# Repeated-row loads and four-batch outlier quantisation in a two-layer attention and feed-forward kernel

## The chip, the cores and the metric

One core of a Trainium2 chip runs one program. The metric is device time in microseconds, median of the runs shown. In what follows PE is TensorE, DVE VectorE, ACT ScalarE, POOL GpSimd, and SP SyncE, which issues the plain DMAs here.

## The reference, cut to what matters

x is 8 batches of 128 rows by 512 columns. Layer 0 adds attention, then a feed-forward part with quantised operands; layer 1 adds attention, then a linear layer with 4-bit weights.

```python
# layer-0 feed-forward (BLK = 16, SELECT = 128, I = 1376)
def _fp8_block_qdq(v):                      # per block of 16 columns
    s = max(max|v| / 448, 1e-8);  return fp8_e4m3(v / s) * s
def _quant_act(x2d, reorder_index, select_num):
    g = max(max|x2d| / (448 * 6), 1e-8)
    xr = (x2d / g)[:, reorder_index];  n = width - select_num
    normal = _fp8_block_qdq(xr[:, :n]);  outl = xr[:, n:]
    q1 = _fp8_block_qdq(outl);  q2 = _fp8_block_qdq(outl - q1)
    return concat([normal, q1, q2]), g
h = silu(A @ Wg.T * g) * (A @ Wu.T * g)
y = _quant_act(h, ri_mid, 128) @ Wd.T * gm
# layer-1 linear layer
scale_eff = scale.astype(f32) * where(mask, 1.0, 0.5)      # per 32 columns of a weight row
w = (q - 8.0) * scale_eff                                  # q: 4-bit values
```

The last 128 columns are the outlier columns. Their two quantised parts q1 and q2 meet the same weight columns, so the kernel adds q1 + q2 and keeps 1376 columns.

## The kernel before, in words

The program is a sequence of blocks with a barrier of all engines after each. Inside a block every engine has its own written order, and engines meet by semaphores. Three blocks of the layer-0 feed-forward part matter here; a "row" is one of the 8 batches, b, with buffers that alternate by u = b % 2.

**Stage G, `ffn0_gather_x` (L1010).** For each row DVE normalises x (`normalize`, L1084), PE turns it, ACT takes the high half (`hi`), DVE the low half (`lo`, L1089), PE multiplies by a selection matrix, ACT copies the product to H (L1075), and DVE takes the maximum of each block of 16 (`row_maxima`, L1094). Woven into DVE's order is the unpacking of the layer-1 weights: 4-bit values (L1106, L1115), then at b = 0 a scaling of the mask bytes (L1117) that waits for all scale and mask loads, at b = 1 a product with the scales (L1119), then one slice of weights per row (L1101). SP issues 16 scale loads (L1029) and 16 mask loads (L1030), each of one DRAM row spread over 16 partitions, then stores the slices to DRAM.

**Stage up, `ffn0_up` (L1154).** For each row DVE scales and quantises the 512 columns (`quantize`), PE turns them (`turn`, L1175), multiplies by the gate and up weights, and DVE forms h in H (L1246) and its block maxima hb (L1249). The stage ends in `whole_scale`: the maximum over everything, through PE, to the scalars g.

**Stage D, `ffn0_down` (L1261).** DVE first makes block scales: `block_scales` (L1146: two scalings, a reciprocal of the scale, another scaling) for row 0, and, after `enter(0)`, for rows 1 to 7. Then, for row b: `enter(b)` divides the 1376 columns by their scales (L1439) and takes the exponent bits (L1442); ACT makes rounding steps of them (`step`, L1380); `leave(b)` rounds by an addition and a subtraction (L1468, L1469), scales back (L1470, `normal_ready`), and then goes through eleven 128-wide instructions for the outlier columns: rest, block maximum, scale, reciprocal, rounding, sum (L1472 to L1479, `a_ready`). DVE's order is `leave(b+1)`, `enter(b+2)`, `add(b-1)`, where `add` (L1489) adds the finished product to X and takes its statistics. PE turns the quantised row in three parts (L1323), ACT takes high halves (L1400) and, after a subtraction on PE, low halves (L1405); PE multiplies part by part, with the last part of row b - 1 inside row b. ACT's order matters:

```python
hi(b, u, 0); hi(b, u, 1)
if b == 0: step(1, 1)
lo(b, u, 0); lo(b, u, 1); hi(b, u, 2)
if more >= 2: step(b + 2, u)
lo(b, u, 2)
```

`rows_loop` runs a body for b = 0, in a hardware loop for the middle rows, and unrolled for the last ones. `Chain` makes each instruction of a DVE chain wait for the one before. The weights of D are turned and split by PE and ACT while DVE starts.

Of the kernel before, what the change touches and what calls it, by code (L numbers as in the profile page):

```python
# [749 lines left out]
def ffn0_prepare_weights(nc, t, sem, ps, ident, mv, rstd, minus_half, w_down, work, pick, W, minus, packed):  # L750
# [4 lines left out]
    with ExitStack() as here:  # L755
# [10 lines left out]
        bm, sc, rs = (sb("p_" + n, [P, NV, NB]) for n in ("bm", "sc", "rs"))  # L766
# [27 lines left out]
        with nc.Block() as block:  # L794
# [170 lines left out]
            @block.vector  # L965
            def _(dve):
                dve.tensor_scalar(rstd[:], mv[:, :, 1:2], EPS, None, ALU.add).then_inc(S["eps_added"], 1)
                dve.tensor_scalar(minus[:], ident[:], -1.0, None, ALU.mult).then_inc(S["minus_ready"], 1)
                dve.wait_ge(S["ri_loaded"], 16)
                dve.wait_ge(S["pid_ready"], 1)  # L970
                dve.tensor_copy(rif[:], ri[:]).then_inc(S["as_float"], 1)
                dve.tensor_copy(pidf[:], pid[:]).then_inc(S["as_float"], 1)
                dve.wait_ge(S["as_float"], 2)

                for k in range(KC):
                    dve.tensor_scalar(pick[:, k], rif[:], pidf[:, k:k + 1], None, ALU.is_equal).then_inc(S["pick_ready"], 1)
# [25 lines left out]

                for s in range(len(units) + 1):
                    if s < len(units) and is_up(s):
                        split_lo(s)
                    if s >= 1:
                        scale_down(s - 1)


def ffn0_gather_x(nc, t, sem, ps, ident, X, mv, rstd, pick, H, xb, g, packed, w_ffn1, w_ffn1_stored):  # L1010

    with ExitStack() as here:
        sb = sb_in_stack(nc, here)
# [10 lines left out]
        with nc.Block() as block:  # L1024
            @block.sync
            def _(sp):
                for i in range(NB1):
                    p = slice(i * 16 % P, i * 16 % P + 16)
                    sp.dma_start(s16[p, i * 16 // P], t["scale"][i].partition_broadcast(16)).then_inc(S["scales_loaded"], 16)  # L1029
                    sp.dma_start(v8[p, i * 16 // P], t["var_mask"][i].partition_broadcast(16)).then_inc(S["scales_loaded"], 16)  # L1030
                for k in range(KC):
                    sp.wait_ge(S["unpacked"], k + 1)
                    sp.dma_start(w_ffn1[k], H[:, k, D:2 * D]).then_inc(w_ffn1_stored, 16)
                sp.wait_ge(w_ffn1_stored, 16 * KC)

            @block.tensor
            def _(pe):
                def turn(b, u):
                    pe.wait_ge(S["xh_ready"], b + 1)

                    pe.wait_ge(S["xt_lo"], b)
                    for k in range(KC):
                        last = pe.transpose(psA(u)[:, k * P:(k + 1) * P], xh[:, u, k * P:(k + 1) * P], ident[:])
                    last.then_inc(S["xt_psum"], 1)
# [36 lines left out]
            def _(dve):  # L1081
                def normalize(b, u):

                    dve.tensor_scalar(xh[:, u], X[:, b], mv[:, b, 0:1], rstd[:, b], ALU.subtract, ALU.mult)\  # L1084
                       .then_inc(S["xh_ready"], 1)
# [22 lines left out]
                for b in range(B):  # L1108
# [45 lines left out]
def ffn0_up(nc, sem, ps, ident, W, H, hb, xb, g):  # L1154

    with ExitStack() as here:
# [5 lines left out]
        names = "max_part max_turned max_whole scale_link a_ready at_psum at_hi at_lo gate_psum up_psum tanh_ready u_ready h_ready hb_ready"  # L1162
# [4 lines left out]
        with nc.Block() as block:  # L1167
# [54 lines left out]
            def _(dve):  # L1222
# [13 lines left out]
                def body(dve, b, u, more):  # L1236
# [5 lines left out]
                    if more:  # L1242
# [7 lines left out]
                       .then_inc(S["hb_ready"], 1)  # L1250

# [9 lines left out]
def ffn0_down(nc, sem, ps, ident, w_down, X, stats, mv, H, hb, g, minus):  # L1261

    MT = len(IT)
    with ExitStack() as here:
        sb = sb_in_stack(nc, here)
        W = [sb(f"Wd{s}", [P, MT, D], F32R) for s in "hl"]
        nsc, inv = sb("d_nsc", [P, B, I0 // BLK]), sb("d_inv", [P, B, I0 // BLK])
        wT = sb("wdT", [P, KC, I0])
        V, E, R, A = sb("d_V", [P, 2, I0]), sb("d_E", [P, I0]), sb("d_R", [P, SELECT]), sb("d_A", [P, 2, MT * P])

        E = [E[:], H[:, 0]]
        bm = sb("d_bm", [P, 3, SELECT // BLK])
# [13 lines left out]
        N = I0 - SELECT  # L1286
        OFFSET = FP8_STEP * FP8_LEAST_NORMAL
        with nc.Block() as block:
# [140 lines left out]
            def _(dve):  # L1429
                rounding = Chain(dve, sem("d_rounding"))  # L1430

                def enter(b, u):
# [6 lines left out]
                    dve.tensor_tensor(blocks(V[:, u]), blocks(H[:, b]), bcast(inv[:, b], BLK), ALU.mult)\  # L1439
# [5 lines left out]
                def leave(b, u):  # L1445

                    link = rounding
                    link.row(b)
                    v, a, o = V[:, u], A[:, u, 0:I0], slice(N, I0)
# [27 lines left out]
                    quantize_fp8(dve, link, v[:, o], E[u][:, o])
                    link(dve.tensor_tensor(blocks(v[:, o]), blocks(v[:, o]), bcast(bm[:, 1], BLK), ALU.mult))
                    dve.tensor_tensor(a[:, o], a[:, o], v[:, o], ALU.add).then_inc(S["a_ready"], 1)  # L1479

                def body(dve, b, u, more):
# [4 lines left out]
                    if not isinstance(b, int) or b >= 1:  # L1486
                        add(b - 1, 1 - u)
# [25 lines left out]
def layer0_ffn(nc, t, sem, ps, ident, X, stats, mv, rstd, minus_half, w_down, w_ffn1, w_ffn1_stored):  # L1513

    with ExitStack() as here:
        sb = sb_in_stack(nc, here)
        H = sb("H", [P, B, I0])
        minus = sb("minus", [P, P], F32R)
        xb, hb, g = sb("xb", [P, B, D // BLK]), sb("hb", [P, B, I0 // BLK]), sb("g", [P, 6])
        with ExitStack() as weights:  # L1520
            sbw = sb_in_stack(nc, weights)
            W = [[sbw(f"W{n}{s}", [P, KC, I0], F32R) for s in "hl"] for n in ("gate", "up")]
            with ExitStack() as reordering:
# [712 lines left out]
```

## Time and profile before

| | us |
|---|---|
| median of 3 runs (lowest, highest) | 1334.96 (1331.77, 1335.21) |
| profiled execution, its own time | 1334.58 |
| its span, first to last instruction | 1332.7 |

Over the span PE is busy 90%, DVE 75%, ACT 47%, POOL 24%; the mean granted TensorE clock is 0.95 of full speed. The page's slices of the span show PE at 9 tenths from the second half on, and several slices below that in the first half, where the granted clock dips as well; the three stages lie between 342 and 649 us. A busy PE is not PE at its peak, since the ends of matmuls are modelled.

### The profile page before, as it was taken

Reading aid. Unit: us, or ns where it says so; the run is one execution under the profiler, and the core shown is the slowest. Engines: PE = TensorE matmul, PEld = TensorE weight load, DVE = VectorE, ACT = ScalarE, POOL = GpSimd, SP = SyncE. Lnnn points to the kernel's source line nnn. Section 1 sums busy time; section 2 is a strip of 40 time slices with the busy share of each in tenths; the row PEclk is TensorE's granted clock in tenths of the full one; section 3 lists DMA queues with packets and bytes.
Section 4 is the critical chain, followed back from the end, with each engine's and each line's share of the span. In section 5 each row is a group of like instructions: output and inputs, shape, how many; then the busy total and the mean of one; then the engine's idle time right before and its main releaser. Section 6 shows DMA issues by size and latency. Waiting matters only on the chain.

```text
span 1332.7 us, 19950 instructions
## 1 busy us (share of the span) xinstructions
PE 1194.6 (90%) x7254; PEld 1041.8 (78%) x7254; DVE 1002.4 (75%) x1876; ACT 628.7 (47%) x1130; POOL 321.3 (24%) x284
## 2 busy tenths in 40 slices
PE   6699997678559996889689999999999999999988
PEld 6588886566448885567579999999999999999877
DVE  4676765688376886899468788787878878787885
ACT  5477774355211111533345556555555646555541
POOL 2566563665100000000311112121111212111132
PEclk9799999799679998899789999999999999999999
DMA  5000000443000002000201101010111101011001
GB/s 205 1 1 0 0 0 1 141 131 93 20 24 1 0 0 72 14 0 0 84 24 41 40 26 55 13 44 25 40 41 32 49 14 43 25 40 33 25 9 56
DMA packets 23952, 48.74 MB, mean 37 GB/s; under 512 B 3248, under 2 KB 6192, under 8 KB 23872
## 3 DMA queue, kind: packets, MB, share of 16 engines
q1 hardware_dynamic: 21280, 39.22, 9.3%
q0 software_dynamic: 2592, 8.46, 2.3%
q8 instruction: 50, 0.82, 0.3%
q14 instruction: 30, 0.25, 0.1%
HBM read 41.70 MB, written 5.96 MB: 36 GB/s over the span
## 4 chain that ended last, share of the span: by engine, by line
PE 47%; DVE 3%; ACT 1%; DMA 0%; issue 0%; SPq 0%; DVEq 0%
PE ps L31 15%; PE ps L32 15%; PE ps L33 15%; PE ps L1828 2%; PE ps L1764 1%; DMA raw_in<-in_Wqkv 0%; DVE stats L2092 0%; DVE X L2039 0%; DVE E L2128 0%; DVE T L1997 0%; DVE Pl L2138 0%; DVE T L2008 0%; DVE XTl L2059 0%; PE ps L1839 0%; DVE xh L2054 0%
## 5 line engine op out<-in xcount | busy, mean ns | idle before, releaser
L2013 DVE TENSOR_TENSOR QT1l<-T,QT1h 128x512 fp32r<-128x512 f32 x64 | 96.6, 1509 | 1.2 <-ACT QT1h L1914 1.2
L550 POOL TENSOR_TENSOR PTl<-PT,PTh 128x512 fp32r<-128x512 f32 x64 | 82.4, 1289 | 61.8 <-ACT PTh L478 61.8
L1983 ACT ACTIVATE ATh<-ps 128x512 fp32r<-128x512 f32 x64 | 38.4, 599 | 100.1 <-PE ps L1828 100.1
L1908 ACT ACTIVATE SW<-ps 64x512 f32<-64x512 f32 x128 | 75.9, 593 | 17.1 <-DVE T L1997 14.5
L1960 ACT ACTIVATE E<-ps 128x512 f32<-128x512 f32 x64 | 38.3, 598 | 94.8 <-PE ps L33 94.8
L1651 POOL TENSOR_TENSOR Wi0l<-stage,Wi0h 128x768 fp32r<-128x768 f32 (+1 forms) x18 | 31.1, 1732 | 204.8 <-ACT Wi0h L1646 204.8
L1651 POOL TENSOR_TENSOR Wi1l<-stage,Wi1h 128x768 fp32r<-128x768 f32 x16 | 29.4, 1837 | 203.7 <-ACT Wi1h L1646 203.7
L31 PE MATMUL ps<-XTh,Wi0h 128*128 128x256 f32 x256 | 75.9, 296 | 0.0
L31 PE MATMUL ps<-XTh,Wi1h 128*128 128x256 f32 x256 | 75.1, 293 | 0.0
L1914 ACT ACTIVATE QT1h<-T 128x512 fp32r<-128x512 f32 x64 | 40.4, 631 | 73.5 <-DVE T L2008 73.5
L32 PE MATMUL ps<-XTl,Wi0h 128*128 128x256 f32 x256 | 73.0, 285 | 0.0
L33 PE MATMUL ps<-XTh,Wi0l 128*128 128x256 f32 x256 | 72.8, 285 | 0.0
L32 PE MATMUL ps<-XTl,Wi1h 128*128 128x256 f32 x256 | 72.5, 283 | 0.0
L33 PE MATMUL ps<-XTh,Wi1l 128*128 128x256 f32 x256 | 72.4, 283 | 0.0
L33 PE MATMUL ps<-V1h,Pl 128*128 128x130 f32 x256 | 70.8, 277 | 0.0
L32 PE MATMUL ps<-V1l,Ph 128*128 128x130 f32 x256 | 70.8, 277 | 0.0
L31 PE MATMUL ps<-V1h,Ph 128*128 128x130 f32 x256 | 67.8, 265 | 3.1 <-DVE XTl L2059 1.6
L598 DVE TENSOR_REDUCE mx<-ps 128x4 f32<-128x512 f32 x64 | 43.8, 685 | 28.4 <-PE ps L367 28.2
L2138 DVE TENSOR_TENSOR Pl<-E,Ph 128x512 fp32r<-128x512 f32 x64 | 45.8, 715 | 24.5 <-ACT Ph L1967 24.4
L2163 DVE TENSOR_TENSOR ATl<-ps,ATh 128x512 fp32r<-128x512 f32 x64 | 43.9, 686 | 25.4 <-ACT ATh L1983 25.4
L31 PE MATMUL ps<-Wo11h,ATh 128*128 128x512 f32 x128 | 55.5, 433 | 0.0
L31 PE MATMUL ps<-Wo10h,ATh 128*128 128x512 f32 x128 | 55.0, 430 | 0.0
(352 smaller groups left out, 4234.6 us busy)
## 6 DMA issues: line engine op xcount, KB each, us to landing
stage<-in_Wqkv SPq DMA_DIRECT2D x30, 384.0 KB, 3.2
stage<-in_Wo SPq DMA_DIRECT2D x28, 256.0 KB, 3.0
ctx_in<-in_ctx SPq DMA_DIRECT2D x8, 256.0 KB, 6.1
X<-in_x SPq DMA_DIRECT2D x1, 2048.0 KB, 11.2
w_down_quantized<-H SPq DMA_DIRECT2D x8, 256.0 KB, 2.0
wdT<-w_down_quantized SPq DMA_DIRECT2D x2, 1024.0 KB, 6.3
out_x<-X SPq DMA_DIRECT2D x8, 256.0 KB, 2.0
wq_in<-in_L_xattn_Wq SPq DMA_DIRECT2D x1, 1024.0 KB, 13.4
```

What stands on the lines that cost most here:

```text
L31: pe.matmul(out, ah, bh, start=start, stop=False)
L32: pe.matmul(out, ah, bl, start=False, stop=False)
L33: return pe.matmul(out, al, bh, start=False, stop=stop)
L550: pool.tensor_tensor(by_group(PTs[1], g), by_head(PT[:, g % 2]), by_group(PTs[0], g).bitcast(F32), ALU.subtract).then_inc(pt_lo, 1)
L598: dve.tensor_reduce(mx[:, g % 2], s, AX.X, ALU.max).then_inc(mx_ready, 1)
L1651: pool.tensor_tensor(lo, src, hi.bitcast(F32), ALU.subtract).then_inc(S["w_lo"], 1)
L1908: act.activation(SW[to * HF:(to + 1) * HF], psQ(half)[(1 - to) * HF:(2 - to) * HF], ACT.Copy)\
L1914: act.activation(QT[0][:, slot(pp, half)], T[:], ACT.Copy).then_inc(S["q_hi"], 1)
L1983: act.activation(AT[0][:, u], psA.rearrange("p (j n) -> p j n", j=J1), ACT.Copy).then_inc(S["at_hi"], 1)
L2013: dve.tensor_tensor(QT[1][:, at], T[:], QT[0][:, at].bitcast(F32), ALU.subtract)\
L2138: dve.tensor_tensor(Pl[:], E[:], Ph[:].bitcast(F32), ALU.subtract).then_inc(S["p_lo"], 1)
L2163: dve.tensor_tensor(AT[1][:, u], psA.rearrange("p (j n) -> p j n", j=J1), AT[0][:, u].bitcast(F32), ALU.subtract).then_inc(S["at_lo"], 1)
```

## The change

In G, four loads (two halves, mask and scale), each of 8 DRAM rows with every row repeated for 16 partitions, replace the 32; the normalised x and the mask bytes lie in spare columns of H. In up, DVE takes the reciprocals of the block maxima after each row's hb. In D, the inverse scales come from these reciprocals in one instruction, min(448 / max, g⁻¹ / 1e-8), and the scales of all rows in two; `enter` and `leave` work on the 1248 normal columns; the outlier columns of four rows go through 512-wide instructions together, half 0 ahead of `leave(0)`, half 1 in three pieces in the bodies of b = 0, 1, 2; the finished outliers replace the raw ones in H (RO) and `leave` copies them. DVE's rows in D are unrolled.

```diff
@@ ffn0_prepare_weights
-        ri, rif, pid, pidf = sb("ri", [P, D], I32), sb("rif", [P, D]), sb("pid", [P, KC], I32), sb("pidf", [P, KC])
+        ri, pid, pidf = sb("ri", [P, D], I32), sb("pid", [P, KC], I32), sb("pidf", [P, KC])
+        rif = ri[:].bitcast(F32)
+        bm = maxima[:, 0:NV]
@@ ffn0_gather_x
-        xh = sb("g_xh", [P, 2, D])
+        xh = [H[:, KC * u:KC * u + KC, 2 * D:2 * D + P] for u in range(2)]
-        v8 = sb("v8", [P, 2, D], mybir.dt.uint8)
+        v8 = H[:, KC + 3, D:D + D // 2].bitcast(mybir.dt.uint8).rearrange("p (h n) -> p h n", h=2)
-                for i in range(NB1):
-                    p = slice(i * 16 % P, i * 16 % P + 16)
-                    sp.dma_start(s16[p, i * 16 // P], t["scale"][i].partition_broadcast(16)).then_inc(S["scales_loaded"], 16)
-                    sp.dma_start(v8[p, i * 16 // P], t["var_mask"][i].partition_broadcast(16)).then_inc(S["scales_loaded"], 16)
+                for h in range(2):
+                    b = slice(h * NB1 // 2, (h + 1) * NB1 // 2)
+                    each = lambda x: x[b].unsqueeze(1).broadcast_to([NB1 // 2, P // (NB1 // 2), D])
+                    sp.dma_start(v8[:, h], each(t["var_mask"])).then_inc(S["scales_loaded"], 16)
+                    sp.dma_start(s16[:, h], each(t["scale"])).then_inc(S["scales_loaded"], 16)
-                        dve.wait_ge(S["scales_loaded"], 16 * 2 * NB1)
+                        dve.wait_ge(S["scales_loaded"], 16 * 4)
@@ ffn0_up, behind the block maxima of row b
+                    dve.wait_ge(S["hb_ready"], b + 1)
+                    dve.reciprocal(rhb[:, b], hb[:, b]).then_inc(S["rhb_ready"], 1)
@@ ffn0_down
-        nsc, inv = sb("d_nsc", [P, B, I0 // BLK]), sb("d_inv", [P, B, I0 // BLK])
+        nsc, inv = hb, rhb
+        VO, EO, AO = (sb("d_" + n, [P, HALF, SELECT]) for n in ("VO", "EO", "AO"))
+        RO = H[:, :, N:I0]
-                    link(dve.scalar_tensor_tensor(R[:], H[:, b, o], g[:, 1:2], a[:, o], ALU.mult, ALU.subtract))
...
-                    dve.tensor_tensor(a[:, o], a[:, o], v[:, o], ALU.add).then_inc(S["a_ready"], 1)
+                    dve.tensor_copy(a[:, N:I0], RO[:, b]).then_inc(S["a_ready"], 1)
+                def outliers_rounded(half):
+                    link, r, c = outlier, slice(half * HALF, (half + 1) * HALF), slice(N // BLK, I0 // BLK)
+                    link(dve.tensor_tensor(by_block(VO[:]), by_block(RO[:, r]), bcast(inv[:, r, c], BLK), ALU.mult))
+                    quantize_fp8(dve, link, flat(VO[:]), flat(EO[:]))
+                def outliers_left(half):
+                    link(dve.tensor_tensor(by_block(AO[:]), by_block(VO[:]), bcast(nsc[:, r, c], BLK), ALU.mult))
+                    link(dve.scalar_tensor_tensor(RO[:, r], RO[:, r], g[:, 1:2], AO[:], ALU.mult, ALU.add))
+                    link(dve.tensor_reduce(bm[:, 0], by_block(RO[:, r]), AX.X, ALU.max, apply_absolute_value=True))
+                    link(dve.tensor_scalar(bm[:, 1], bm[:, 0], 1.0 / FP8_MAX, LEAST, ALU.mult, ALU.max))
+                    link(dve.reciprocal(bm[:, 2], bm[:, 1]))
+                def outliers_left_rounded(half):
+                    link(dve.tensor_tensor(by_block(VO[:]), by_block(RO[:, r]), bcast(bm[:, 2], BLK), ALU.mult))
+                    quantize_fp8(dve, link, flat(VO[:]), flat(EO[:]))
+                    link(dve.tensor_tensor(by_block(VO[:]), by_block(VO[:]), bcast(bm[:, 1], BLK), ALU.mult))
+                    link(dve.tensor_tensor(RO[:, r], VO[:], AO[:], ALU.subtract))
                 def body(dve, b, u, more):
                     if more:
                         leave(b + 1, 1 - u)
                     if more >= 2:
                         enter(b + 2, u)
+                    if b == 0:
+                        outliers_rounded(1)
+                    if b == 1:
+                        outliers_left(1)
+                    if b == 2:
+                        outliers_left_rounded(1)
-                scales(slice(0, 1))
+                link(dve.tensor_scalar(most[:], g[:, 1:2], 1.0 / LEAST, None, ALU.mult))
+                link(dve.tensor_scalar(inv[:], rhb[:], FP8_MAX, most[:], ALU.mult, ALU.min))
                 enter(0, 0)
-                scales(slice(1, B))
+                link(dve.tensor_scalar(nsc[:], hb[:], g[:, 1:2], 1.0 / FP8_MAX, ALU.mult, ALU.mult))
+                link(dve.tensor_scalar(nsc[:], nsc[:], LEAST, -1.0, ALU.max, ALU.mult))
+                outliers_rounded(0)
+                outliers_left(0)
+                outliers_left_rounded(0)
                 leave(0, 0)
                 enter(1, 1)
-                rows_loop(body, last=3)(dve)
+                for b in range(B):
+                    body(dve, b, b % 2, B - 1 - b)
```

## Rows read from the trace of the kernel before

**Rows 1.** Stretches G, D: us; busy PE, PEld, DVE, ACT, POOL; granted clock; DMA; GB/s.
```profile
342.60:381.80 39.20, 24.88 (x97) 18.91 (x97) 21.32 (x38) 9.32 (x16) 0.00 (x0) 0.76 0.12 37
...
525.20:649.40 124.20, 99.30 (x431) 76.77 (x431) 100.66 (x168) 45.58 (x78) 0.18 (x2) 0.90 0.07 23
```

**Rows 2.** Timeline of DVE in G: start us, us, line; in brackets idle time before.
```profile
358.63 0.69 DVE L1117 TENSOR_SCALAR H<-v 128x1024 f32<-128x1024 uint8 x1 [10.94 <-DMA v<-in_var_mask]
359.36 0.69 DVE L1094 TENSOR_REDUCE xb<-ps 128x32 f32<-128x512 f32 x1
...
362.27 0.69 DVE L1094 TENSOR_REDUCE xb<-ps 128x32 f32<-128x512 f32 x1
...
366.45 0.69 DVE L1094 TENSOR_REDUCE xb<-ps 128x32 f32<-128x512 f32 x1 [1.76 <-ACT H L1075]
...
378.64 0.69 DVE L1094 TENSOR_REDUCE xb<-ps 128x32 f32<-128x512 f32 x1 [1.04 <-ACT H L1075]
```

**Rows 3.** Timeline of SP's queue in G: first and last of 32 loads.
```profile
342.67 0.33 SPq L1029 DMA_DIRECT2D H<-in_scale  x1
...
356.93 0.42 SPq L1030 DMA_DIRECT2D v<-in_var_mask  x1
```

**Rows 4.** Timeline of ACT in G: the first copy to H.
```profile
349.74 0.60 ACT L1075 ACTIVATE H<-ps 128x512 f32<-128x512 f32 x1 [3.82 <-PE ps L1055]
```

**Rows 5.** Waits of PE in D: us in total, times, longest.
```profile
PE ps L31 <- ACT d_ATl L1405: 14.8, 12, 3.1
```

**Rows 6.** Timeline of ACT in D: `step(2)`.
```profile
558.35 1.44 ACT L1380 ACTIVATE d_E<-d_E,d_least 128x1376 f32<-128x1376 f32 x1 [9.28 <-DVE d_E L1442]
```

**Rows 7.** Timeline of PE in D: first product, rows 1 and 7.
```profile
548.35 0.77 PE L31 MATMUL ps<-Wdh,d_ATh 128*128 128x512 f32 x1 [3.08 <-ACT d_ATl L1405]
...
556.91 1.04 PE L1323 MATMUL ps<-ident,d_A 128*128 128x128 f32 x8
...
633.18 1.04 PE L1323 MATMUL ps<-ident,d_A 128*128 128x128 f32 x8
...
642.94 0.39 PE L33 MATMUL ps<-Wdh,d_ATl 128*128 128x512 f32 x1
```

**Rows 8.** DMA issues by form: KB each, median us from issue to landing.
```profile
wq_in<-in_L_xattn_Wq SPq DMA_DIRECT2D x1, 1024.0 KB, 13.4
...
w_ffn_unpacked<-H SPq DMA_DIRECT2D x4, 256.0 KB, 2.0
```

**Rows 9.** Groups of DVE instructions by form in D: busy us, mean ns of one.
```profile
L1150 DVE RECIPROCAL d_inv<-d_nsc 128x602 f32<-128x602 f32 x1 | 3.9, 3917 | 0.0
L1442 DVE TENSOR_SCALAR d_E<-d_V 128x1376 int32<-128x1376 int32 x4 | 3.5, 878 | 0.1
...
L1150 DVE RECIPROCAL d_inv<-d_nsc 128x86 f32<-128x86 f32 x1 | 0.7, 691 | 0.0
...
L1148 DVE TENSOR_SCALAR d_nsc<-hb,g 128x602 f32<-128x602 f32 x1 | 0.5, 529 | 0.0
```

**Rows 10.** Timeline of up, DVE and PE: end of a quantisation, and its turning.
```profile
438.06 0.29 DVE L718 TENSOR_TENSOR u_A<-u_A,u_V 128x128 f32<-128x128 f32 x1
...
439.23 0.60 PE L1175 MATMUL ps<-ident,u_A 128*128 128x128 f32 x4
```

**Rows 11.** Timeline of DVE at the start of up: a 512-wide rounding.
```profile
383.02 0.69 DVE L724 TENSOR_TENSOR u_V<-H,u_inv 128x512 f32<-128x512 f32 x1
...
386.12 0.56 DVE L726 TENSOR_TENSOR u_A<-u_V,u_sc 128x384 f32<-128x384 f32 x1
```

**Rows 12.** Timeline of DVE in D: outliers of row 0, and the last addition.
```profile
540.44 0.35 DVE L1472 SCALAR_TENSOR_TENSOR d_R<-H,g,d_A 128x128 f32<-128x128 f32 x1
...
543.74 1.59 DVE L1439 TENSOR_TENSOR d_V<-H,d_inv 128x1376 f32<-128x1376 f32 x1
...
645.48 0.75 DVE L1491 SCALAR_TENSOR_TENSOR X<-ps,g,X 128x512 f32<-128x512 f32 x1 [7.64 <-PE ps L33]
```

**Rows 13.** One line of layer 1: ns min/median/max, first and last start.
```profile
L1997 DVE TENSOR_TENSOR T<-ps,rope_q x64: 673/680/692, 665.7 to 1277.1; 128x512 f32<-128x512 f32 x64
```

More of the change, by code:

```diff
@@ L747, in need, with ffn0_prepare_weights @@
         eng.wait_ge(sem, value)
-def ffn0_prepare_weights(nc, t, sem, ps, ident, mv, rstd, minus_half, w_down, work, pick, W, minus, packed):
+def ffn0_prepare_weights(nc, t, sem, ps, ident, mv, rstd, minus_half, w_down, work, pick, W, minus, packed, maxima):
     with ExitStack() as here:
@@ L762, in ffn0_prepare_weights @@
         idx = sb("idx_mid", [P, len(IT)], I32)
-        ri, rif, pid, pidf = sb("ri", [P, D], I32), sb("rif", [P, D]), sb("pid", [P, KC], I32), sb("pidf", [P, KC])
+        ri, pid, pidf = sb("ri", [P, D], I32), sb("pid", [P, KC], I32), sb("pidf", [P, KC])
+        rif = ri[:].bitcast(F32)
         wh, wl = sb("p_wh", [P, 2, KC, P], F32R), sb("p_wl", [P, 2, KC, P], F32R)
         NB = 512 // BLK
-        bm, sc, rs = (sb("p_" + n, [P, NV, NB]) for n in ("bm", "sc", "rs"))
+        bm = maxima[:, 0:NV]
+        sc, rs = (sb("p_" + n, [P, NV, NB]) for n in ("sc", "rs"))
         names = ("idx_loaded ri_loaded pid_ready pick_ready minus_ready in_psum in_hi in_lo w_psum bm_ready sc_ready rs_ready "
@@ L1042, in turn @@
                     for k in range(KC):
-                        last = pe.transpose(psA(u)[:, k * P:(k + 1) * P], xh[:, u, k * P:(k + 1) * P], ident[:])
+                        last = pe.transpose(psA(u)[:, k * P:(k + 1) * P], xh[u][:, k], ident[:])
                     last.then_inc(S["xt_psum"], 1)
@@ L1082, in normalize @@
                 def normalize(b, u):
-                    dve.tensor_scalar(xh[:, u], X[:, b], mv[:, b, 0:1], rstd[:, b], ALU.subtract, ALU.mult)\
+                    dve.tensor_scalar(xh[u], X[:, b].rearrange("p (k n) -> p k n", k=KC), mv[:, b, 0:1], rstd[:, b], ALU.subtract, ALU.mult)\
                        .then_inc(S["xh_ready"], 1)
@@ L1115, in _ @@
                         link(dve.tensor_scalar(q1[:, 1::2], packed[:], 4, 15, ALU.logical_shift_right, ALU.bitwise_and))
-                        dve.wait_ge(S["scales_loaded"], 16 * 2 * NB1)
-                        link(dve.tensor_scalar(sc1, v8[:], 0.5, 0.5, ALU.mult, ALU.add))
+                        dve.wait_ge(S["scales_loaded"], 16 * 4)
+                        link(dve.tensor_scalar(sc1, v8, 0.5, 0.5, ALU.mult, ALU.add))
                     if b == 1:
@@ L1161, in ffn0_up @@
         T = sb("u_T", [P, I0])
-        names = "max_part max_turned max_whole scale_link a_ready at_psum at_hi at_lo gate_psum up_psum tanh_ready u_ready h_ready hb_ready"
+        names = "max_part max_turned max_whole scale_link a_ready at_psum at_hi at_lo gate_psum up_psum tanh_ready u_ready h_ready hb_ready rhb_ready"
         S = {n: sem("u_" + n) for n in names.split()}
@@ L1266, in ffn0_down @@
         W = [sb(f"Wd{s}", [P, MT, D], F32R) for s in "hl"]
-        nsc, inv = sb("d_nsc", [P, B, I0 // BLK]), sb("d_inv", [P, B, I0 // BLK])
+        nsc, inv = hb, rhb
         wT = sb("wdT", [P, KC, I0])
-        V, E, R, A = sb("d_V", [P, 2, I0]), sb("d_E", [P, I0]), sb("d_R", [P, SELECT]), sb("d_A", [P, 2, MT * P])
-        E = [E[:], H[:, 0]]
-        bm = sb("d_bm", [P, 3, SELECT // BLK])
+        N = I0 - SELECT
+        V, E, A = sb("d_V", [P, 2, N]), sb("d_E", [P, N]), sb("d_A", [P, 2, MT * P])
+        E = [E[:], H[:, 0, 0:N]]
+        HALF = B // 2
+        VO, EO, AO = (sb("d_" + n, [P, HALF, SELECT]) for n in ("VO", "EO", "AO"))
+        RO = H[:, :, N:I0]
+        bm = sb("d_bm", [P, 3, HALF, SELECT // BLK])
+        most = sb("d_most", [P, 1])
         least = sb("d_least", [P, 1])
@@ L1447, in leave @@
                     link = rounding
-                    link.row(b)
-                    v, a, o = V[:, u], A[:, u, 0:I0], slice(N, I0)
+                    v, a = V[:, u], A[:, u]
                     dve.wait_ge(S["steps"], b + 1)
@@ L1455, in leave @@
                         for i, m in enumerate(parts):
-                            c, s = slice(m.start * P, min(m.stop * P, I0)), slice(m.start * P // BLK, min(m.stop * P, I0) // BLK)
+                            c, s = slice(m.start * P, min(m.stop * P, N)), slice(m.start * P // BLK, min(m.stop * P, N) // BLK)
                             dve.scalar_tensor_tensor(v[:, c], E[u][:, c], OFFSET, v[:, c], ALU.add, ALU.add).then_inc(S["part_up"], 1)
@@ L1464, in leave @@
                         dve.wait_ge(S["normal_ready"], b + NP)
-                        link.n += 2
-                        link.base -= 2
                     else:
+                        link.row(b)
                         link(dve.scalar_tensor_tensor(v, E[u], OFFSET, v, ALU.add, ALU.add))
                         link(dve.scalar_tensor_tensor(v, E[u], OFFSET, v, ALU.add, ALU.subtract))
-                        dve.tensor_tensor(blocks(a), blocks(v), bcast(nsc[:, b], BLK), ALU.mult).then_inc(S["normal_ready"], 1)
+                        dve.tensor_tensor(blocks(a[:, 0:N]), blocks(v), bcast(nsc[:, b, 0:N // BLK], BLK), ALU.mult)\
+                           .then_inc(S["normal_ready"], 1)
@@ L1471, in leave @@
                         dve.wait_ge(S["normal_ready"], b + 1)
-                    link(dve.scalar_tensor_tensor(R[:], H[:, b, o], g[:, 1:2], a[:, o], ALU.mult, ALU.subtract))
-                    link(dve.tensor_reduce(bm[:, 0], blocks(R[:]), AX.X, ALU.max, apply_absolute_value=True))
+                    dve.tensor_copy(a[:, N:I0], RO[:, b]).then_inc(S["a_ready"], 1)
+                outlier = Chain(dve, sem("d_outlier"))
+                by_block = lambda x: x.rearrange("p b (k e) -> p b k e", e=BLK)
@@ new lines, in _ @@
+                flat = lambda x: x.rearrange("p b n -> p (b n)")
+                def outliers_rounded(half):
[3 more added lines that the diff above has]
+                def outliers_left(half):
+                    link, r, c = outlier, slice(half * HALF, (half + 1) * HALF), slice(N // BLK, I0 // BLK)
+                    link(dve.tensor_tensor(by_block(AO[:]), by_block(VO[:]), bcast(nsc[:, r, c], BLK), ALU.mult))
+                    link(dve.scalar_tensor_tensor(RO[:, r], RO[:, r], g[:, 1:2], AO[:], ALU.mult, ALU.add))
+                    link(dve.tensor_reduce(bm[:, 0], by_block(RO[:, r]), AX.X, ALU.max, apply_absolute_value=True))
@@ L1474, in leave @@
                     link(dve.tensor_scalar(bm[:, 1], bm[:, 0], 1.0 / FP8_MAX, LEAST, ALU.mult, ALU.max))
                     link(dve.reciprocal(bm[:, 2], bm[:, 1]))
-                    link(dve.tensor_tensor(blocks(v[:, o]), blocks(R[:]), bcast(bm[:, 2], BLK), ALU.mult))
-                    quantize_fp8(dve, link, v[:, o], E[u][:, o])
-                    link(dve.tensor_tensor(blocks(v[:, o]), blocks(v[:, o]), bcast(bm[:, 1], BLK), ALU.mult))
-                    dve.tensor_tensor(a[:, o], a[:, o], v[:, o], ALU.add).then_inc(S["a_ready"], 1)
+                def outliers_left_rounded(half):
+                    link, r = outlier, slice(half * HALF, (half + 1) * HALF)
+                    link(dve.tensor_tensor(by_block(VO[:]), by_block(RO[:, r]), bcast(bm[:, 2], BLK), ALU.mult))
+                    quantize_fp8(dve, link, flat(VO[:]), flat(EO[:]))
+                    link(dve.tensor_tensor(by_block(VO[:]), by_block(VO[:]), bcast(bm[:, 1], BLK), ALU.mult))
+                    link(dve.tensor_tensor(RO[:, r], VO[:], AO[:], ALU.subtract))
@@ L1485, in body @@
                         enter(b + 2, u)
-                    if not isinstance(b, int) or b >= 1:
+                    if b == 0:
[4 more added lines that the diff above has]
+                        outliers_left_rounded(1)
+                    if b >= 1:
                         add(b - 1, 1 - u)
@@ L1518, in layer0_ffn @@
         minus = sb("minus", [P, P], F32R)
+        rhb = sb("rhb", [P, B, I0 // BLK])
         xb, hb, g = sb("xb", [P, B, D // BLK]), sb("hb", [P, B, I0 // BLK]), sb("g", [P, 6])
@@ L1527, in layer0_ffn @@
                 work = H[:].rearrange("p b i -> p (b i)")
-                ffn0_prepare_weights(nc, t, sem, ps, ident, mv, rstd, minus_half, w_down, work, pick, W, minus, packed)
+                ffn0_prepare_weights(nc, t, sem, ps, ident, mv, rstd, minus_half, w_down, work, pick, W, minus, packed, xb)
                 ffn0_gather_x(nc, t, sem, ps, ident, X, mv, rstd, pick, H, xb, g, packed, w_ffn1, w_ffn1_stored)
-            ffn0_up(nc, sem, ps, ident, W, H, hb, xb, g)
-        ffn0_down(nc, sem, ps, ident, w_down, X, stats, mv, H, hb, g, minus)
+            ffn0_up(nc, sem, ps, ident, W, H, hb, rhb, xb, g)
+        ffn0_down(nc, sem, ps, ident, w_down, X, stats, mv, H, hb, rhb, g, minus)
 G1, J1, E1 = 8, 4, 128
```

16 lines of the change are left out of this document (6 added, 10 removed).

## The prediction

> **What bounds the kernel now.** I read the table of stretches first, to see which stages leave TensorE (PE) short of work. Layer 1, the second half of the span, keeps PE full, and the change does not touch it. The change lives in three barrier-closed stages ahead of that. Stage G (normalise and turn x, unpack layer-1 weights) is 39.2 us with PE busy 24.88 and granted clock 0.76; stage D (layer-0 down) is 124.2 us with PE busy 99.30, VectorE (DVE) busy 100.66, clock 0.90 [rows 1]. Each starts and ends at a barrier, so time saved inside one moves everything behind it.
>
> Second, DVE's timeline in G: before L1117 it is idle for 10.94 us, released by the mask load; eight row maxima (L1094) then run from 359.36 to 378.64, and the second and third stand 4.18 us apart where the last five steps average 2.44 [rows 2]. SyncE's queue explains the idle time: 32 loads issued one after another from 342.67 to 356.93, 0.46 us each [rows 3]. What else the first maximum needs, ScalarE's (ACT) copy, was done at 350.34 [rows 4].
>
> Third, the waits of PE in D: 14.8 us in 12 waits, all for ACT's low halves [rows 5]. ACT is not slow. Its queue is in order, and the low half of part 2 of row b stands behind `step(b+2)`, which at 558.35 had itself waited 9.28 us for DVE's exponents [rows 6]. So DVE paces D: PE starts row 1 at 556.91 and row 7 at 633.18, 12.71 us a row, while row 7, with DVE no longer in the way, takes 9.8 (633.18 to 643.2) [rows 7].
>
> **The change, part by part.**
>
> *Loads in G.* 28 of 32 issues go. Four issues at 0.46 end at 344.5. Landing: none of the old loads spans 128 partitions from repeated rows, so I bound it by the nearest rows: 2.0 us for 256 KB, 13.4 for 1 MB queued behind others [rows 8]. These are 64 and 128 KB, so I take 2.0: landed at 346.5. Anything up to 5 us after the issue costs nothing, because the limit is then ACT's copy at 350.34 and L1117 (0.69) fits before it. The first maximum moves from 359.36 to about 350.4: -8.96. PE's 9 us hole closes too, so the slow 4.18 step (PE came back at the 1.2 GHz level) becomes an ordinary 2.5: -1.65. Sum -10.6; bounds -8 (the clock falls anyway, loads 1 us late) and -11.4. What is late next is the ordinary loop of 2.5 us a row. The four stores to DRAM follow the unpacking, which moves earlier with it.
>
> The Trainium skill (DMA: Bandwidth & Descriptors, section "Why a DMA increments its semaphore by 16 and not by 1") says that a load issued from SyncE uses the largest number of DMA engines up to 16 that divides the outermost dimension of both patterns; the new source begins with 8 rows, so eight. No row here shows it. By it the landing would be, as an estimate, up to twice mine, still inside the 5 us; it is why rival A below gets 5 in 100 and not 2.
>
> *Buffers in G and the weight stage.* Normalised x in spare columns of H, the in-place float copy of the index, and the borrowed maxima buffer change addresses, not counts or widths: 0 (bounds -0.2, +0.5: a normalise of the same width at half rate would add 0.3 to eight, half of them beside PE).
>
> *Reciprocals in up.* One reciprocal of 128x86 per row: 0.69 [rows 9], 0.75 with its wait for `hb_ready`, eight times. Rows 0 to 6: it delays the next row's quantisation. In row 3 `a_ready` came at 438.35 and PE reached the turning at 439.23, slack 0.88 [rows 10]: covered by 0.1. With address arithmetic in the loop the cover may fail by a tenth or two: I take +0.2 in all, bounds 0 and 2. Row 7: nothing covers it, it stands ahead of the whole maximum: +0.75. Sum +0.95.
>
> *Start of D.* Removed: the scale chain of rows 1 to 7, about 6 us, of which the 602-wide reciprocal is 3.92 [rows 9], and row 0's own chain. Added: three 688-wide scalings (0.53 for 602 wide gives 0.6 each), one tiny one, and half 0 of the batched outliers, all ahead of `leave(0)`. A five-instruction 512-wide round (scale, exponent, step, add, subtract) is 3.10, from L724 at 383.02 to L726 at 386.12 [rows 11]. Half 0 is two such rounds, five more 512-wide ones at 0.69 to 0.75 plus links (3.7), and a 32-wide scaling and reciprocal (0.6): 10.5. The normal columns shrink from 1376 to 1248. From 0.69 at 512 wide [rows 11] and 1.59 at 1376 [rows 12] that is 0.13 off each of the tensor-tensor kind: `leave` = 3 x 1.49, `enter` = 1.49 + 0.8 (0.88 at 1376 less 0.07 [rows 9]). DVE then runs 525.2 + 0.8 + 2.3 + 1.2 + 10.5 + 4.5 = 544.5 when row 0 can be turned (PE has turned the weights before that, so row 0 is now what is late), copy and `enter(1)` to 547.1, ACT's step (1.44, now 1.32 [rows 6]) to 548.5, low halves, first product 549.1. Before: 548.35 [rows 7]. So +0.75.
>
> *Rows of D.* Removed from each row: the 128-wide outlier chain, 540.44 to 543.74 = 3.30 [rows 12], and 0.6 of width; added: a copy of 0.26. DVE's row falls from about 12.2 to 8.6 (4.5 + 0.25 + 2.3 + 1.6 for the addition and its statistics), below PE's 9.8. But rows 1, 2 and 3 also carry the second half in three lumps of 3.1, 2.85 and 4.55. Walked forward, exponents (DVE) against PE's start of a row: exponents(2) 555.6, PE row 1 at 557.65 (556.91 + 0.75); exponents(3) 565.7, row 2 at 567.4; exponents(4) 577.2, row 3 at 577.2. PE waits where exponents + 1.8 (ACT's step and low half) comes after its start + 0.8: row 3 waits 1.0, ends 587.95. Exponents(5) come after the 4.55 lump at 590.45: row 4 waits 3.5, ends 601.2. Exponents(6) 599.1 and (7) 607.8 are in time: rows 5, 6, 7 take 9.8 each, last part 2.3: the last addition starts at 632.9, before 645.48 [rows 12]. That is -12.6; I give 0.6 back for clock lost in the 3.5 us wait: -12.0. Bounds: -14 (neither wait shows) and -7 (each of the two waits is followed by 2.5 us of low clock).
>
> **Sum.** -10.6 + 0.95 - 12.0 = -21.65 from the profiled execution's 1334.58 (span 1332.7) gives 1312.9. The median of the runs, 1334.96, lies 0.4 above that execution, so I say 1313.
>
> **Rivals.**
> A. The four loads don't land sooner. For: no row has such a pattern, and 1 MB took 13.4 [rows 8]; landing at 344.5 + 13.4 = 357.9 leaves only about 1 of the 10.6. Against: 256 KB in 2.0. Time 1323. Chance 5.
> B. The lumps pace D. For: they are as long as the cover they use up, and each wait can drop PE to its lower level, as in the 0.90 of D [rows 1]. Against: two rows only. D gains 6 to 7: 1318. Chance 12.
> C. The reciprocals show in every row of up, because the slack of 0.88 is almost what they cost: seven more times 0.75, 1318. Chance 7.
> D. Slower than before: the batched outlier instructions walk four strided rows with a repeated scale, and DVE pays for it by the element. Seven of the 12 in a half have such patterns, 14 x 0.69 = 9.7 us; at a factor f this adds 9.7 x (f - 1), all of it on the path once PE's waits have no cover left, so it decides from f = 1 + 21.65 / 9.7 = 3.2; at f = 4 the time is 1342. Against: the rotary product L1997, four-level patterns with a repeated operand, takes 0.68 at 512 wide [rows 13], as the flat 0.69. Chance 3.
> E. The gains are given back behind the stages, by a barrier or a transfer not shortened; I see none, since layer 1's loads are issued after D's barrier. Time 1335. Chance 3.
>
> **How the numbers follow.** Forecast 70 in 100, its own range 1309 to 1317 (the bounds of the terms, less likely all at one end). B and C reach 1318 to 1320, A 1323. The 8-in-10 range is 1308.5 to 1321. Less than 0.3% (4 us) can't be told from no change here. Faster: forecast + A + B + C = 94; same: E, 3; slower: D, 3.
>
> **What would show it.** G: L1117 with no wait for a load of more than 1 us, the first maximum at about 350 (from the same stage start), eight maxima within 18 us, clock of the stage above 0.85. Up: PE without gaps in the middle rows, stage longer by 0.7 to 1. D: first product within 1.5 us of the old place, one PE wait of 3 to 4 us in row 4 and one of 1 in row 3, others near 0.2; stage of 112 us. The prediction is wrong if L1117 still waits over 5 us, if a 512-wide outlier instruction takes over 0.9, or if PE waits for ACT in every row of D.

## The result, and the profile after

The changed kernel took 1310.4 us (median of 4 runs, 1309.81 to 1311.07) against 1334.45 (4 runs, 1331.77 to 1335.21) for the kernel before: ratio 0.983, 95% interval [0.9815, 0.9845], 24 us less. The forecast was 1313.0, its range 1308.5 to 1321. The profiled execution of the changed kernel took 1310.09 us, span 1308.3.

Stretches of the changed kernel, in the columns of [rows 1]: stages G, up and D, then two rows of D, row 0 and row 4, each from the start of its products or turning to the next turning.

```profile
342.55:371.00 28.45, 22.89 (x97) 17.04 (x97) 21.18 (x38) 9.49 (x16) 0.00 (x0) 0.86 0.14 51
371.00:515.40 144.40, 127.83 (x609) 108.55 (x609) 111.27 (x222) 16.08 (x16) 0.03 (x1) 0.94 0.00 0
515.40:627.66 112.26, 95.58 (x431) 74.14 (x431) 88.28 (x117) 45.34 (x78) 0.23 (x3) 0.91 0.07 26
539.14:545.90 6.76, 6.76 (x26) 5.45 (x27) 6.62 (x7) 1.12 (x3) 0.00 (x0) 0.85 0.00 0
577.59:591.40 13.81, 11.43 (x49) 8.99 (x47) 13.50 (x14) 5.95 (x9) 0.00 (x0) 0.88 0.00 0
```

The same for the kernel before, only what [rows 1] does not have: the up stage, and row 0's products in D.

```profile
381.80:525.20 143.40, 127.41 (x609) 108.37 (x609) 106.59 (x214) 16.08 (x16) 0.02 (x1) 0.94 0.00 0
548.35:556.91 8.56, 8.56 (x25) 6.78 (x26) 8.12 (x15) 0.72 (x2) 0.00 (x0) 0.65 0.00 0
```

In the stretches G went from 39.2 to 28.45 and D from 124.2 to 112.26 [rows 1]; up grew from 143.4 to 144.4. I cut the spans at DVE's first instruction of each stage and at D's last addition, which gives the terms to a tenth (us):

| profiled execution | until G | G | up | D to its last addition | after it |
|---|---|---|---|---|---|
| before | 342.71 | 39.16 | 143.36 | 120.25 | 687.22 |
| changed | 342.66 | 28.42 | 144.34 | 108.32 | 684.56 |
| changed, profiled again (e8) | 342.37 | 28.29 | 144.03 | 108.48 | 686.73 |

The three stages give -10.74 + 0.98 - 11.93 = -21.69; the forecast had -10.6 + 0.95 - 12.0 = -21.65. Another 2.66 us of the 24.4 by which the span is shorter lie behind D, in layer 1.

DVE in G of the changed kernel, the answer to [rows 2]:

```profile
347.89 0.69 DVE L1120 TENSOR_SCALAR H<-H 128x1024 f32<-128x1024 uint8 x1 [0.24 <-DMA H<-in_scale]
350.39 0.69 DVE L1097 TENSOR_REDUCE xb<-ps 128x32 f32<-128x512 f32 x1 [1.81 <-ACT H L1078]
...
353.33 0.69 DVE L1097 TENSOR_REDUCE xb<-ps 128x32 f32<-128x512 f32 x1
...
355.59 0.69 DVE L1097 TENSOR_REDUCE xb<-ps 128x32 f32<-128x512 f32 x1
...
367.85 0.69 DVE L1097 TENSOR_REDUCE xb<-ps 128x32 f32<-128x512 f32 x1 [1.03 <-ACT H L1078]
```

The wait for the load is 0.24 us where it was 10.94. The first maximum now waits for ACT's copy, and the eight take 17.46 us from the first start to the last, where they took 19.28. The third follows the second after 2.26 us, where it took 4.18.

SP's queue in the changed kernel, all four loads (compare [rows 3]):

```profile
342.62 0.78 SPq L1032 DMA_DIRECT2D H<-in_var_mask  x1
343.46 0.60 SPq L1033 DMA_DIRECT2D H<-in_scale  x1
344.12 0.60 SPq L1032 DMA_DIRECT2D H<-in_var_mask  x1
344.76 0.60 SPq L1033 DMA_DIRECT2D H<-in_scale  x1
```

DVE in the changed kernel, the end of up, then the start of D: the last reciprocal of up and the maximum behind it, the first two instructions of D, the first and the last instruction of half 0, and the first and the last two of `leave(0)`: PE turns row 0 when L1477 has ended.

```profile
511.93 0.69 DVE L1255 RECIPROCAL rhb<-hb 128x86 f32<-128x86 f32 x1
512.53 0.81 DVE L1138 TENSOR_REDUCE g<-hb 128x1 f32<-128x688 f32 x1
...
515.42 0.15 DVE L1530 TENSOR_SCALAR d_most<-g 128x1 f32<-128x1 f32 x1 [0.54 <-PEq L1170]
515.61 0.58 DVE L1531 TENSOR_SCALAR rhb<-rhb,d_most 128x688 f32<-128x688 f32 x1
...
519.60 0.69 DVE L1489 TENSOR_TENSOR d_VO<-H,rhb 128x512 f32<-128x512 f32 x1
...
529.37 0.69 DVE L1507 TENSOR_TENSOR H<-d_VO,d_AO 128x512 f32<-128x512 f32 x1
530.10 1.46 DVE L1475 SCALAR_TENSOR_TENSOR d_V<-d_E,d_V 128x1248 f32<-128x1248 f32 x1
...
533.08 1.46 DVE L1477 TENSOR_TENSOR d_A<-d_V,hb 128x1248 f32<-128x1248 f32 x1
534.58 0.23 DVE L1480 COPY d_A<-H 128x128 f32<-128x128 f32 x1
```

PE in D of the changed kernel: its waits for ACT's low halves and for row 0 (us in total, times, longest), and then, from its timeline, the first turning and product, and where rows 1, 3, 4 and 5 start.

```profile
PE ps L31 <- ACT d_ATl L1414: 4.9, 9, 2.4
PE ps L1332 <- DVE d_A L1477: 1.5, 1, 1.5
```

```profile
534.60 1.97 PE L1332 MATMUL ps<-ident,d_A 128*128 128x128 f32 x8 [1.53 <-DVE d_A L1477]
539.14 0.77 PE L31 MATMUL ps<-Wdh,d_ATh 128*128 128x512 f32 x1 [0.45 <-ACT d_ATl L1414]
545.90 1.03 PE L1332 MATMUL ps<-ident,d_A 128*128 128x128 f32 x8
...
566.51 1.04 PE L1332 MATMUL ps<-ident,d_A 128*128 128x128 f32 x8
568.24 0.51 PE L31 MATMUL ps<-Wdh,d_ATh 128*128 128x512 f32 x1 [0.69 <-ACT d_ATl L1414]
...
577.59 1.04 PE L1332 MATMUL ps<-ident,d_A 128*128 128x128 f32 x8
581.00 0.50 PE L31 MATMUL ps<-Wdh,d_ATh 128*128 128x512 f32 x1 [2.38 <-ACT d_ATl L1414]
591.40 1.04 PE L1332 MATMUL ps<-ident,d_A 128*128 128x128 f32 x8
```

PE's waits for the low halves fell from 14.8 us in 12 [rows 5] to 4.9 in 9, and two of these nine hold 3.07: row 3's and row 4's, behind the lumps of the second half.

### The profile page after: what moved, and what is told of

It reads as the page before. It is cut to its first block, busy times and chain, and to the rows that moved or that the text cites. A ratio compares the mean times of both kernels' runs of the same rounds, so it can differ in the third digit from the quotient of the medians.

```text
span 1308.3 us, 19807 instructions
## 1 busy us (share of the span) xinstructions
PE 1187.3 (91%) x7254; PEld 1035.8 (79%) x7254; DVE 993.3 (76%) x1832; ACT 628.5 (48%) x1130; POOL 321.5 (25%) x284
## 4 chain that ended last, share of the span: by engine, by line
PE 48%; DVE 3%; ACT 1%; DMA 0%; issue 0%; SPq 0%; DVEq 0%
PE ps L31 15%; PE ps L32 15%; PE ps L33 15%; PE ps L1864 2%; PE ps L1800 1%; DMA raw_in<-in_Wqkv 0%; DVE E L2164 0%; DVE stats L2128 0%; DVE X L2075 0%; DVE T L2033 0%; DVE xh L2090 0%; DVE XTl L2095 0%; PE ps L1875 0%; DVE Pl L2174 0%; PE ps L1894 0%
## 5 line engine op out<-in xcount | busy, mean ns | idle before, releaser
L598 DVE TENSOR_REDUCE mx<-ps 128x4 f32<-128x512 f32 x64 | 43.8, 685 | 28.4 <-PE ps L367 28.2
```

Of the source, the lines that this page charges most:

```text
L598: dve.tensor_reduce(mx[:, g % 2], s, AX.X, ALU.max).then_inc(mx_ready, 1)
```

## The experiments

Ratios are to the kernel before, with 95% intervals. "Stage" values are cut as in the table above.

**e1 and e2: the two parts apart.** e1 is the kernel before with the four loads alone; e2 is the changed kernel with the 32 loads back (the diff is e2's, e1's is its reverse).

```
-    for h in range(2):
-        b = slice(h * NB1 // 2, (h + 1) * NB1 // 2)
...
+    for i in range(NB1):
+        p = slice(i * 16 % P, i * 16 % P + 16)
+        sp.dma_start(s16[p, i * 16 // P], t["scale"][i].partition_broadcast(16))...
...
```

> The kernel before with the four repeated-row loads alone. Theory (the issue queue of 32 loads holds back stage G, nothing else of G matters): G shorter by 10.6 us, as in the changed kernel, up and D as before; 1334.5 - 10.6 = 1323.9. Rival (part of the 10.7 us of G comes from the moved buffers or needs the later edits): G gains under 8 us, 1327 or more. A low-clock spell at the start of layer 1 (2.7 us, in the profile of before, not in the one of after) may come or go: plus or minus 2.7.

> The changed kernel with the 32 loads back. Theory (the terms add): 1310.4 + 10.7 = 1321, up 1.0 us longer and D 11.9 us shorter than before. Rival (the two gains share something, such as the TensorE clock carried from stage to stage): less than 9 or more than 13 us above the changed kernel.

e1 took 1324.02 us against 1335.02 (0.9925 [0.9912, 0.9939]), -11.0; G 28.95, D 118.70. e2 took 1322.88 (0.9911 [0.9896, 0.9926]), -12.1; G 39.31, D 108.68. The parts add: 23.1 against the 24 of both, and each shortens its own stage. The other's stage stays, but for 1.55 us of D in e1 that its edit doesn't touch: two executions of the same code differ by that much there (row 0's products had a granted clock of 1.00 in e1, of 0.65 before). The four profiles with the changed kernel's D lie closer, 108.32 to 108.68 (changed, e2, e7, e8).

**e7: what the loads cost.** The changed kernel with sixteen loads of two rows each, the same bytes.

```
-    for h in range(2):
...
+    for i in range(0, NB1, 2):
+        p = slice(i * 16 % P, i * 16 % P + 32)
+        each = lambda x: x[i:i + 2].unsqueeze(1).broadcast_to([2, 16, D])
...
```

> The changed kernel with sixteen loads of two rows of 16 partitions each in place of four loads of eight rows: the same bytes at the same place in SP's program, four times the issues; everything else as changed. Theory (what the loads cost is their issue on SP, one after the other): with 0.46 to 0.65 us an issue, twelve issues more end 5.5 to 7.8 us later, about 1.8 us of that is slack behind the four loads (the first row then waits 1.81 us for ScalarE), so the first row's maximum starts 3.7 to 6 us later than 350.4 and the time is 4 to 6 us above the changed kernel, some 1315 against 1310.4. Rival (the four loads are quick because their rows repeat, and it is the landing of the last one that counts, not the number of issues): first row's maximum within 1 us of 350.4, the time unchanged at 1310 to 1311.

1321.47 us against 1331.11 (0.9927 [0.9902, 0.9952]). First and last issue on SP's queue, then DVE's timeline in G of this kernel:

```profile
342.18 0.80 SPq L1032 DMA_DIRECT2D H<-in_var_mask  x1
...
352.26 0.61 SPq L1033 DMA_DIRECT2D H<-in_scale  x1
```

```profile
355.64 0.69 DVE L1120 TENSOR_SCALAR H<-H 128x1024 f32<-128x1024 uint8 x1 [8.44 <-DMA H<-in_scale]
356.37 0.69 DVE L1097 TENSOR_REDUCE xb<-ps 128x32 f32<-128x512 f32 x1
...
359.28 0.69 DVE L1097 TENSOR_REDUCE xb<-ps 128x32 f32<-128x512 f32 x1
...
362.94 0.69 DVE L1097 TENSOR_REDUCE xb<-ps 128x32 f32<-128x512 f32 x1 [1.25 <-ACT H L1078]
```

This G starts at 342.21, the changed kernel's at 342.66. Counted from there, twelve issues more end 8.0 us later, 0.66 each, and the first maximum starts 6.4 later, a little over the 3.7 to 6 that the issue theory gave; the rival, that only the last landing counts, falls. The time was missed: it is 10 to 11 us above the changed kernel's two medians, which were not run beside it (by the ratios to the kernel before, 12 to 13), and not 4 to 6. G grew by 7.45, 1.0 more than that, since the third maximum also came slowly again behind PE's hole (3.66 us after the second; the clock of this G was 0.78); another 2 to 4 us are behind D, as below.

**e5: the reciprocals back in down**, as one 688-wide instruction ahead of the scalings.

```
-    dve.wait_ge(S["hb_ready"], b + 1)
-    dve.reciprocal(rhb[:, b], hb[:, b]).then_inc(S["rhb_ready"], 1)
...
+    link(dve.reciprocal(rhb[:], hb[:]))
```

> The changed kernel with one 688-wide reciprocal at the start of D instead of eight 86-wide ones in up. Theory (in up the reciprocals are hidden but for the last, 0.55 us; in D the wide one costs 4.5 us, from 3.92 at 602 wide, all ahead of the first row): D 4.5 longer, up 0.55 shorter, 4 us over the changed kernel. Rival (the reciprocals slow every row of up): up shorter by 4 us or more, no loss.

1317.13 us (0.9884 [0.9866, 0.9903]), 5.3 above the changed kernel run beside it (e8). The reciprocal takes 4.45 us, and row 0 is turned 4.5 later in D than in e8, as expected. D as a whole is only 3.24 longer: row 0 took 1.6 more, its products at a lower clock, and rows 1 and 4, which have less to wait for, took 1.5 and 1.3 less. Up is 1.05 shorter, but 0.73 of this is its first row, where no edit is. Stage by stage that is 2.2 of the 4.5 by which the two profiled spans differ; of the rest, 1.47 lies ahead of G and 0.6 in G, which the edit doesn't touch, and its cause stays open. So the reciprocals in up are worth their place, and rival C, which had them show in every row, is out: without them up is not 5 us shorter.

**e6: both halves of the outliers ahead of row 0**, so that no row carries a lump; the added lines stand between half 0 and `leave(0)`.

```
-    if b == 0:
-        outliers_rounded(1)
-    if b == 1:
-        outliers_left(1)
-    if b == 2:
-        outliers_left_rounded(1)
...
+    outliers_rounded(1)
+    outliers_left(1)
+    outliers_left_rounded(1)
```

> The changed kernel with the second half of the outliers also ahead of the first row, so that no row of D carries a lump. Theory (the second half lies beside TensorE's rows but for the waits of rows 1, 3 and 4 and the low clock behind them, 4.5 to 5 us in all): D 10.5 longer at its start, 4.5 to 5 shorter in its rows, 5 to 6 us over the changed kernel. Rival (VectorE's total work sets D, so the place of the lumps does not matter): within 1 us of the changed kernel.

1316.62 us (0.9878 [0.986, 0.9895]), 4.8 above; D 114.59, 6.1 above e8. PE's waits in D of this kernel, then the starts of rows 1 and 7:

```profile
PE ps L1332 <- DVE d_A L1477: 12.2, 1, 12.2
...
PE ps L31 <- ACT d_ATl L1414: 1.9, 8, 0.5
```

```profile
557.46 1.03 PE L1332 MATMUL ps<-ident,d_A 128*128 128x128 f32 x8
...
617.54 1.03 PE L1332 MATMUL ps<-ident,d_A 128*128 128x128 f32 x8
```

One wait of 12.2 us takes the place of the lumps', and rows 1 to 7 then start 10.0 us apart. Without lumps PE paces D, so it is the lumps that cause the waits of rows 3 and 4, and they cost less there than in front: row 0 is turned 10.5 later than in e8, and the rows win back 4.4.

**e3, e4 and e9: ACT's low half of part 2 ahead of `step(b+2)`**, in the changed kernel (e3; e9 is e3 again, beside e8) and in the kernel before (e4).

```
     hi(b, u, 2)
+    lo(b, u, 2)
     if more >= 2:
         step(b + 2, u)
-    lo(b, u, 2)
```

> The changed kernel with ScalarE's low half of part 2 ahead of step(b+2). Theory (the waits of rows 1, 3 and 4 in D, 0.34 + 0.69 + 2.38 us, and the low clock behind the last, 1.4 us, come from the low half standing behind a step that waits for VectorE's lumps): D shorter by 4 to 5 us, about 1306; no wait for the low half over 0.5 us in rows 1 to 4. Rival (VectorE's lumps themselves pace D): the waits move to the turning of rows 3 and 4 and D keeps its length, 1310.

> The kernel before with ScalarE's low half ahead of the step. Theory (VectorE paces D before, at 12.4 us a row, whatever ScalarE's order): rows of TensorE still 12 us and more apart, and only its lag behind VectorE at the end shrinks, by 4 to 6 us, about 1329.5. Rival (ScalarE's order is what paced D): rows 10 us apart, D shorter by 12 us or more, 1322 or less.

> The changed kernel once more, beside the next three. Theory (layer 1 behind D is 684.6 to 689.6 us long whatever stands ahead of it, by low-clock spells in its first 50 us; the changed kernel's profile happened to hold the shortest): G 28.4 to 29, D 108.5, layer 1 between 686 and 690 in this profile; 23 us under before. Rival (the change itself spares layer 1 its low-clock spell): layer 1 again near 684.6, 24.5 us under before.

> The changed kernel with the low half ahead of the step, on the same chip as the changed kernel. In the first look D was 105.1 us against 108.3. Theory: D 105.1 again, and 2.5 to 3.5 us under the changed kernel. Rival (what D gains comes back as low clock at the start of layer 1): within 1 us of the changed kernel.

e3 took 1310.72 us (0.9821 [0.9806, 0.9835]), e4 1330.93 (0.9977 [0.9966, 0.9988]), e8 1311.81 (0.9835 [0.9817, 0.9853]), e9 1309.78 (0.9824 [0.9807, 0.9841]). D fell to 105.14 in e3 and 105.15 in e9, 3.2 to 3.3 below the changed kernel's, and by 3.6 to 116.68 in e4 (4 to 6 expected; it is 2.0 below the D of e1, which has the same code there but for the order). PE's waits in D, e9:

```profile
PE ps L31 <- ACT d_ATl L1414: 1.5, 6, 0.5
```

and e4, whose rows still start 12.58 us apart (last two lines: rows 1 and 7):

```profile
PE ps L1331 <- ACT d_ATh L1400: 10.5, 7, 3.0
...
PE ps L31 <- ACT d_ATl L1405: 2.4, 2, 2.2
```

```profile
551.76 1.03 PE L1323 MATMUL ps<-ident,d_A 128*128 128x128 f32 x8
...
627.22 1.03 PE L1323 MATMUL ps<-ident,d_A 128*128 128x128 f32 x8
```

In e4 the wait moves one instruction on, to the high half behind the same DVE: before the change DVE paced D, not ACT's order. In the changed kernel the order is worth 3.2 us of D (expected 4 to 5), and e3's time missed the 1306 that I had expected of it: the medians of e9 and e8 differ by 2.0 (2.5 to 3.5 expected) with intervals that overlap. That e3's order is faster is shown for the stage, not for the time.

**Where the last 2.7 us are from.** Columns as above (the granted clock is the third number from the end), 30 to 45 and 45 to 60 us after D's last addition: before, changed, and changed again (e8).

```profile
675.48:690.48 15.00, 11.03 (x66) 10.26 (x67) 10.44 (x21) 7.17 (x15) 0.00 (x0) 0.79 0.00 1
690.48:705.48 15.00, 15.00 (x99) 14.17 (x98) 11.11 (x22) 8.52 (x15) 1.84 (x1) 0.87 0.10 27
```

```profile
653.74:668.74 15.00, 10.32 (x77) 9.54 (x78) 11.39 (x23) 7.86 (x16) 0.00 (x0) 1.00 0.01 2
668.74:683.74 15.00, 15.00 (x112) 14.12 (x111) 11.58 (x27) 9.72 (x18) 2.13 (x1) 1.00 0.11 28
```

```profile
653.17:668.17 15.00, 10.27 (x71) 9.33 (x72) 11.36 (x23) 7.73 (x16) 0.00 (x0) 0.94 0.01 2
668.17:683.17 15.00, 15.00 (x109) 14.29 (x108) 11.89 (x25) 8.64 (x17) 1.83 (x1) 0.94 0.10 28
```

The work is the same; the clock is not, also between two executions of one kernel (changed 684.56 and 686.73 us behind D; low half first 688.52 and 686.96). Over the eleven profiles this part takes 684.55 to 689.62 us, shortest where both windows have 1.00 (the changed kernel and e6). The kernels with the changed D span this whole range, the three with the old one 687.22 to 688.41, so the change does not spare layer 1 its low clock. So some 2 us of the 24 are luck of the executions: run again as e8, the changed kernel is 22.0 below the kernel before, and the stages give 21.7. What decides the clock there was not tried.

## Why the prediction was right, point by point

- **Loads in G.** Right, -10.74 for -10.6; e1 and e2 show that it is the loads; e1 has none of the moved buffers, and its G of 28.95 is no shorter, so these cost nothing. Two sizes inside were off and hidden: issues stood 0.64 to 0.84 us apart, not 0.46, and the last load had landed 3.1 us after its start, not 2.0. Together they put L1120 at 347.89. Of that only 0.24 was waiting, since L1118 kept DVE until 347.65, and the limit was ACT's copy, done at 350.30, so the slack paid for both. The first maximum came 8.92 earlier in the stage (8.96). The slow step, from the second maximum to the third, became 2.26 us (not 2.5). Rival A is out.
- By the rule of the Trainium skill (DMA: Bandwidth & Descriptors, section "Why a DMA increments its semaphore by 16 and not by 1") these loads use eight engines; from that the prediction had, as an estimate, up to twice its landing of 2.0, so 4 us. The measured 3.1 lies between the two. No row counts the engines, but the mean busy share of the 16 (the last number but one of these lines) is in line with the rule: 0.51 in the busiest half microsecond of these loads, and 0.14 in that of e7's loads, for whose two rows the rule gives two. First the changed kernel, then e7:

```profile
345.50:346.00 0.50, 0.09 (x1) 0.12 (x1) 0.41 (x2) 0.37 (x1) 0.00 (x0) 0.50 0.51 159
```

```profile
346.50:347.00 0.50, 0.50 (x3) 0.40 (x2) 0.50 (x2) 0.00 (x0) 0.00 (x0) 0.50 0.14 43
```

- **Reciprocals in up.** The mechanism right, the total (+0.98 for +0.95) half by luck. From row 0's hidden values to row 7's takes 108.19 us against 108.25 before: rows cost 0, not 0.2. The end grew by 0.56, not 0.75, as the maximum starts 0.60 after the reciprocal does, and not 0.69 plus a wait. The other 0.48 is in the first row, where no edit is, and it goes with the clock: over the eleven profiles that row takes 28.2 to 28.4 us where its granted clock is 0.76, and 28.9 to 29.4 where it is 0.72 or 0.73, in kernels with the reciprocals and without (e3 and e9, one kernel, differ by 0.8). So the change's own part is about 0.5.
- **Start of D.** Half 0 took 519.60 to 530.10, 10.50 as added up; 512-wide instructions on strided rows with a repeated scale took 0.69 as flat ones do, which ends rival D (f is 1.0). Row 0 was turned 19.2 us into D (forecast 19.3), and the first product came 0.6 later in the stage than before (+0.75).
- **Rows of D.** -11.93 for -12.0, the path right and the sizes in part by luck. Row starts, from the stage's start: forecast 32.4, 42.2, 52.0, 62.75, 76.0, 85.8, 95.6; measured 30.5, 41.1, 51.1, 62.2, 76.0, 86.0, 96.0. The errors cancel. DVE ran a little faster than added up, so that the exponents that row 4 waits for were done 63.8 us into D, not 65.25, and the waits were 0.69 and 2.38, not 1.0 and 3.5 (the sign of 3 to 4 us in row 4 was missed). Against that, the low clock behind row 4's wait cost 1.4, not the 0.6 that was given back: the row took 13.8, at clock 0.88, and 10.0 and 2.38 account for the rest. And a row without lumps takes 10.0, not 9.8; the forecast's own row says so, since 633.18 to 643.2 is 10.0 [rows 7]. Row 0's products took 6.76 us, not 8.56, at a granted clock of 0.85 instead of 0.65, after a wait of 0.45 where it had been 3.08 [rows 7]. That shortened nothing, since row 4 waits for DVE either way: in e8 they took 5.85, PE then waited 1.23 in row 1, and D took 108.48. Rival B had PE wait in a way that costs half of D's gain; e6 shows both that the lumps do make these waits and that they are small. One part no run has alone is the unrolling of DVE's rows: before, `enter` starts 12.4 to 12.8 us apart in the hardware loop and 12.1 outside it, so the loop took up to 1.8 us of DVE's time in D.
- **Behind the stages.** Nothing is given back (rival E). The 2.6 us that the time lies below the forecast are mostly layer 1's clock, which the forecast had as constant; e8, run again, lies 1.2 below it.

## What to carry to other kernels

Add up a batched edit instruction by instruction and walk it forward row by row against the engine that paces next: the waits that it makes are then seen ahead, in their rows. When work is taken off the pacing engine and some of it must stay, compare putting it in front with spreading it into rows that have cover; here spreading was worth 4.8 us. Loads that only repeat rows were paid here by the number of their issues, so fold the repeat into the access pattern until something else is late, and no further.

## What the runs showed that I had not expected

An issue of a repeated-row load takes 0.60 us (the first of a stage 0.78 or 0.80) whether it brings eight rows (64 or 128 KB) or two (16 or 32 KB, 0.61), where one of a single row to 16 partitions (8 or 16 KB) takes 0.42 [rows 3]: at 16 KB both forms occur, so the step is in the pattern, not in the bytes. And the same instructions of layer 1's first 60 us run at a granted clock of 0.79 or 1.00 over the same 15 us in different executions of programs that are alike there; the part behind D took 684.55 to 689.62 us.
